# Self-attention with the work between its scores in a new order, x split one step ahead, and each stack read by one load of 112 partitions

### What is the reference?

```python
qkv = x @ qkv_w.T + qkv_b
qkv = jnp.transpose(qkv.reshape(B, N, 3, H, hd), (2, 0, 3, 1, 4))
q, k, v = (qkv[0], qkv[1], qkv[2])
...
q = q * cos + _rotate_half(q) * sin
k = k * cos + _rotate_half(k) * sin
attn = jnp.einsum('abhqd,abhkd->abhqk', q, k) * scale
attn = jax.nn.softmax(attn, axis=-1)
out = jnp.einsum('abhqk,bhkd->abhqd', attn, v)
```

### What was edited?

The work between scores goes to the odd heads: MT1 and QK0 after head 1, the last outputs of the sequence before after 3, QK1 after 5, outputs 0, 1, 2 after 7, 11, 15, V and MT0 after 9, QT and KT after 13. ScalarE's and VectorE's parts follow in the same places. x of sequence i + 3 is split in step i, by ScalarE at head 12 and by GpSimd after the rotary sums; before, x of sequence i + 2 was split at the start of step i. The stacks in DRAM have 64 rows for each half in place of 48, the 16 spare rows of the first half are filled with ones once, and a stack is read by one transfer of 112 rows in place of two of 48.

```diff
+            def spare_rows():
+
+                sp.wait_ge(stacks_ones, 1)
+                for par in range(2):
+                    for kind in range(2):
+                        sp.dma_start(stacks_dram[par, kind, 0, ROWS:SIDE, :],
+                                     k_stack[0][0:SIDE - ROWS].rearrange("r s t -> r (s t)").bitcast(F32)).then_inc(spare_rows_out, 16)
...
                     for kind, stack in ((0, q_stack), (1, k_stack)):
-                        for c in range(2):
-                            sp.dma_start(stack[l.n % STACKS][SIDE * c:SIDE * c + ROWS].rearrange("r s t -> r (s t)").bitcast(F32),
-                                         stacks_dram[l.par, kind, c]).then_inc(stack_in[l.n % STACKS], 16)
+                        sp.dma_start(stack[l.n % STACKS][0:SIDE + ROWS].rearrange("r s t -> r (s t)").bitcast(F32),
+                                     stacks_dram[l.par, kind].rearrange("c r n -> (c r) n")[0:SIDE + ROWS]
+                                     ).then_inc(stack_in[l.n % STACKS], 16)
...
                 for n in range(H):
                     scores(s, t, n)
-                    if n == 0 and t.inside():
+                    if n == 1 and t.inside():
                         maxima_turned(i, "MT1", 1, t)
-                    if n == 1 and x.inside():
-                        outputs(i, x, GROUPS - 1)
                     if n == 1 and p.inside():
                         qk(i, 0, p)
-                    if n == 4 and p.inside():
+                    if n == 3 and x.inside():
+                        outputs(i, x, GROUPS - 1)
+                    if n == 5 and p.inside():
                         qk(i, 1, p)
-                    if n == 5 and t.inside():
-                        outputs(i, t, 0)
-                    if n == 7 and p.inside():
+                    if n % GH == 3 and n > GH and t.inside():
+                        outputs(i, t, n // GH - 1)
+                    if n == 9 and p.inside():
                         fill(i, "V")
                         for q in range(TT):
                             last = product(pe, ps_g[BANK["V"]][:, q * D:(q + 1) * D],
                                            lambda l, c: x_hl[:, l, c, q * P:(q + 1) * P],
                                            lambda r, c: w_qkv[:, r, c, 2 * D:3 * D])
                         last.then_inc(full[BANK["V"]], 1)
-                    if n == 8 and s.inside():
+                    if n == 9 and s.inside():
                         maxima_turned(i, "MT0", 0, s)
-                    if n == 9 and t.inside():
-                        outputs(i, t, 1)
-                    if n == 10 and p.inside():
+                    if n == 13 and p.inside():
                         fill(i, "QT")
                         pe.wait_ge(roped, TT * p.n + TT)
                         turn(i, "QT", lambda o, m: t1[:, m, o * P:(o + 1) * P])
-                    if n == 12 and p.inside():
                         fill(i, "KT")
                         turn(i, "KT", lambda o, m: t1[:, m, D + o * P:D + (o + 1) * P])
-                    if n == 13 and t.inside():
-                        outputs(i, t, 2)
...
+            def x_parts(b, i):
+
+                act.wait_ge(xT_in[b.par], 16 * (b.n // 2 + 1))
+                if i is not None:
+                    act.wait_ge(full[BANK["V"]], use(i, "V"))
+                act.copy(x_hl[:, 0], xT[b.par][:]).then_inc(x_hi, 1)
...
                 for n in range(H):
-                    if n == 0 and p.inside():
-                        act.wait_ge(xT_in[p.par], 16 * (p.n // 2 + 1))
-                        if p.n >= 1:
-                            act.wait_ge(full[BANK["V"]], use(i - 1, "V"))
-                        act.copy(x_hl[:, 0], xT[p.par][:]).then_inc(x_hi, 1)
                     if t.inside():
                         act.wait_ge(t_full, H * t.n + n + 1)
                         if n % GH == 0 and H * t.n + n >= RING:
                             act.wait_ge(pv_done, GROUPS * t.n + n // GH - 1)
                         act.activation(probs[:, n % RING], ps_t[n % 2].rearrange("p (t q) -> p t q", t=TT),
                                        ACT.Exp).then_inc(exp_done, 1)
-                    if n == 0 and t.inside():
+                    if n == 1 and t.inside():
                         maxima_out(i, "MT1", 1, t)
-                    if n == 1 and x.inside():
-                        group_out(x, GROUPS - 1)
                     if n == 2 and 0 <= i.n - S_FIRST - 1 < S_PIECES:
                         j = i.n - S_FIRST - 1
                         act.wait_ge(s_in[j % 2], 16 * (j // 2 + 1))
                         act.copy(piece_part(0, j), s_raw[j % 2][:, 0:columns_of(j)]).then_inc(s_hi, 1)
-                    if n == 5 and t.inside():
-                        group_out(t, 0)
-                    if n == 8 and s.inside():
+                    if n == 3 and x.inside():
+                        group_out(x, GROUPS - 1)
+                    if n % GH == 3 and n > GH and t.inside():
+                        group_out(t, n // GH - 1)
+                    if n == 9 and s.inside():
                         maxima_out(i, "MT0", 0, s)
-                    if n == 9 and t.inside():
-                        group_out(t, 1)
-                    if n == 10 and p.inside():
+                    if n == 12 and (p + 1).inside() and p.inside():
+                        x_parts(p + 1, i)
+                    if n == 13 and p.inside():
                         if p.n >= 1:
                             act.wait_ge(q_out[(p - 1).par], 16 * SLOTS * ((p - 1).n // 2 + 1))
                         hi_of(i, "QT", q_hl, q_hi)
-                    if n == 12 and p.inside():
                         if p.n >= 1:
                             act.wait_ge(k_out[(p - 1).par], 16 * SLOTS * ((p - 1).n // 2 + 1))
                         hi_of(i, "KT", k_hl, k_hi)
-                    if n == 13 and t.inside():
-                        group_out(t, 2)
...
                     if n == 1 and p.inside():
                         rope(i, 0, p)
-                    if n == 4 and p.inside():
+                    if n == 5 and p.inside():
                         rope(i, 1, p)
-                    if n == 7 and p.inside():
+                    if n == 9 and p.inside():
                         bank = fetch(i, "V")
                         if x.inside():
                             dve.wait_ge(pv_done, GROUPS * (x.n + 1))
                         dve.tensor_tensor(v_aug[p.n % VS][:, :, :, 0:HD], bank.rearrange("p (t h d) -> p t h d", t=TT, d=HD),
                                           v_b.rearrange("p (h d) -> p h d", d=HD).unsqueeze(1).broadcast_to([P, TT, H, HD]),
                                           ALU.add).then_inc(read[BANK["V"]], 1)
-                    if n == 10 and p.inside():
+                    if n == 13 and p.inside():
                         lo_of(i, "QT", q_hl, q_hi, p)
-                    if n == 12 and p.inside():
                         lo_of(i, "KT", k_hl, k_hi, p)
...
+            def x_rest(b):
+                pool.wait_ge(x_hi, b.n + 1)
+                pool.tensor_tensor(x_hl[:, 1], xT[b.par][:], x_hl[:, 0].bitcast(F32), ALU.subtract).then_inc(x_lo, 1)
+
             def step(i):
                 p = i + 2
                 if p.inside():
-                    pool.wait_ge(x_hi, p.n + 1)
-                    pool.tensor_tensor(x_hl[:, 1], xT[p.par][:], x_hl[:, 0].bitcast(F32), ALU.subtract).then_inc(x_lo, 1)
                     for tile in range(TT):
                         pool.wait_ge(read[BANK[f"QK{tile}"]], use(i, f"QK{tile}"))
                         pool.tensor_tensor(t1[:, tile], t1[:, tile], t2[:, tile], ALU.add).then_inc(rope_b, 1)
@@ -786,6 +793,8 @@
                         if p.n == 0:
                             pool.wait_ge(bias_step, 2 * TT + 1 + 2 * tile + 2)
                         pool.tensor_tensor(t1[:, tile], t1[:, tile], roped_b[:, tile], ALU.add).then_inc(roped, 1)
+                    if (p + 1).inside():
+                        x_rest(p + 1)
...
-    stacks = dram("stacks", (2, 2, KC, SLOTS * HD, HALF * N))
+    stacks = dram("stacks", (2, 2, KC, SIDE, HALF * N))
```

More of the change, by code:

```diff
@@ L252, in self_attention @@
         stack_in = [sem(f"stack_in{p}") for p in range(STACKS)]
+        spare_rows_out = sem("spare_rows_out")
         m_in = [sem(f"m_in{c}") for c in range(2)]
@@ L368, in step @@
                         sp.wait_ge(stacks_ones, STACKS)
+                        sp.wait_ge(spare_rows_out, 4 * 16)
                     if l.n >= STACKS:
@@ L394, in step @@
                     if p.n >= 2:
-                        sp.wait_ge(stack_in[(p - 2).n % STACKS], 64 * ((p - 2).n // STACKS + 1))
+                        sp.wait_ge(stack_in[(p - 2).n % STACKS], 32 * ((p - 2).n // STACKS + 1))
                     parts_out(p, 0, q_hl, (0, 1, 0), q_out)
@@ L403, in step @@
                     sp.dma_start(piece_raw(j), piece_source(j)).then_inc(s_in[j % 2], 16)
```

(5 more changed lines are left out.)

### Where does the old version spend its time?

How to read it: one execution, slowest core, us unless ns; L and a number is a source line. 1 busy time by engine, 2 the same in 40 slices (tenths; PEclk the granted TensorE clock), 3 DMA queues, 4 the chain that set the end, 5 groups by cost and what they waited for, 6 DMA issues and landing times. The chain is left out here.

```text
span 961.8 us, 19423 instructions
## 1 busy us (share of the span) xinstructions
PE 834.3 (87%) x6018; PEld 669.7 (70%) x6019; DVE 630.7 (66%) x1473; ACT 473.0 (49%) x1104; POOL 406.6 (42%) x424
## 2 busy tenths in 40 slices
PE   3579899998889978699999998799979999999993
PEld 2456565555556544388888887587869999988883
DVE  5356776767757654157777776766637777838886
ACT  1125666665656657245656654234425455523443
POOL 4432343333334300367777761077750000057773
PEclk9588999989979959799999999999989999999997
DMA  2787999899998982556666641257744555534642
GB/s 76 184 226 173 246 233 242 237 253 240 236 230 200 217 229 79 84 106 138 143 142 145 138 143 66 88 197 238 244 143 139 163 167 172 164 94 132 197 130 89
DMA packets 194516, 162.65 MB, mean 169 GB/s; under 512 B 82576, under 2 KB 179472, under 8 KB 191376
## 3 DMA queue, kind: packets, MB, share of 16 engines
q1 hardware_dynamic: 177808, 134.50, 54.3%
q0 software_dynamic: 6144, 16.79, 5.3%
q10 hardware_dynamic: 10496, 10.49, 3.3%
HBM read 81.91 MB, written 75.37 MB: 164 GB/s over the span
## 5 line engine op out<-in xcount | busy, mean ns | idle before, releaser
L750 DVE TENSOR_REDUCE neg_m<-ps_s 128x2 f32<-128x512 f32 x256 | 164.7, 686 | 43.9 <-PE ps_s L444 43.8
L615 ACT ACTIVATE probs<-ps_t 128x512 f32<-128x512 f32 x256 | 145.9, 599 | 72.5 <-PE ps_t L450 68.3
L444 PE MATMUL ps_s<-k_stack,q_stack 48*128 48x256 f32 x512 | 114.6, 332 | 27.8 <-ACT probs L615 15.3
L111 PE MATMUL ps_f<-w_cross,w_sgu 128*128 128x512 f32 x552 | 133.5, 391 | 0.6 <-issue 0.6
L444 PEld LDWEIGHTS ps_s<-k_stack,q_stack 48*128 48x128 f32 x512 | 76.1, 199 | 80.9 <-issue 55.0
L2131 POOL DMA_INDIRECT w_gu<-expert_outputs,pos x64 | 65.0, 1016 | 153.8 <-DMA expert_outputs<-low 135.3
L450 PE MATMUL ps_t<-q_stack,k_stack 49*128 49x256 f32 x512 | 116.9, 336 | 2.7 <-ACT probs L615 2.7
L111 PEld LDWEIGHTS ps_f<-w_cross,w_sgu 128*128 128x128 f32 x552 | 100.8, 188 | 19.9 <-issue 0.7
L111 PE MATMUL ps_g<-w_qkv,x_hl 128*128 128x512 f32 (+1 forms) x384 | 96.2, 403 | 18.5 <-DVE w_qkv L676 11.3
L111 PEld LDWEIGHTS ps_g<-w_qkv,x_hl 128*128 128x128 f32 x384 | 70.5, 226 | 40.9 <-issue 12.4
L1705 PEld LDWEIGHTS ps_f<-w_sdn,hid_hl 128*128 128x128 f32 x576 | 74.7, 191 | 15.2 <-DVE hid_hl L1989 4.7
(11 more groups left out here) (209 smaller groups left out, 1653.8 us busy)
## 6 DMA issues: line engine op xcount, KB each, us to landing
stacks<-q_hl SPq DMA_DIRECT2D x48, 256.0 KB, 3.0
stacks<-k_hl SPq DMA_DIRECT2D x48, 256.0 KB, 4.8
q_stack<-stacks SPq DMA_DIRECT2D x32, 384.0 KB, 6.3
k_stack<-stacks SPq DMA_DIRECT2D x32, 384.0 KB, 9.5
expert_rows<-no_rows ACTq DMA_DIRECT2D x16, 640.0 KB, 5.2
low<-expert_rows SPq DMA_DIRECT2D x79, 128.0 KB, 2.1
expert_outputs<-low SPq DMA_DIRECT2D x79, 128.0 KB, 1.8
x2T_parts<-x_hl SPq DMA_DIRECT2D x32, 256.0 KB, 2.3
```

What stands on the lines that cost most here:

```text
L111: last = pe.matmul(out, lhs(l, c), rhs(r, c), start=(n == 0), stop=(n == len(todo) - 1))
L444: by_query = pe.matmul(ps_s[(H * s.n + n) % SCORES][:, k * N:(k + 1) * N], q[q_rows, slab, k * P:(k + 1) * P], kk[q_rows, slab, :], start= ...
L615: act.activation(probs[:, n % RING], ps_t[n % 2].rearrange("p (t q) -> p t q", t=TT), ACT.Exp).then_inc(exp_done, 1)
L750: dve.tensor_reduce(neg_m[c][:, :, row], ps_s[(H * s.n + n) % SCORES].rearrange("p (t k) -> p t k", t=TT), AX.X, ALU.max, negate=True).the ...
```

### What were the times without the change?

| | before |
|---|---|
| time, median of 3 runs (lowest to highest) | 962.12 us (960.13 to 970.23) |
| span of the profiled execution | 961.8 us |
| TensorE matmuls, busy | 834.3 us (87%) |
| VectorE, busy | 630.7 us (66%) |
| ScalarE, busy | 473.0 us (49%) |
| GpSimd, busy | 406.6 us (42%) |
| first and last score by query begin | 46.7 and 374.9 us |

### Did it help?

New time over old: 1.0397, so slower.

The kernel became slower: 1001.82 us (median of 4 runs, 998.62 to 1003.54) beside 966.17 us for the kernel before in the same comparison; the ratio is 1.0397, with a 95% interval of 1.0355 to 1.0439. In self-attention every engine does less in the same time, and the transfers idle for part of it.

What follows compares the result with a forecast made beforehand. It took TensorE's idle time and lowered clock as the losses in a 20.6 us self-attention step; half back, 1.7 us over some 15 full steps, made 26 us, small terms about cancelling: 937 us, range 922 to 960.

Steps and rivals of the forecast that it cites:

- The new order puts work after each second score, so that both engines can catch up.: Self-attention: work after every second score lets VectorE and ScalarE catch up on maxima and exponentials, for which TensorE idled 1.8 us a step.
- Half of two losses of TensorE: Self-attention step: half of TensorE's 1.8 us idle and 1.7 us low-clock loss returns, 1.7 us a step, 26 us in all.
- the next limit: Self-attention: VectorE, with its 0.685 us maxima, was to limit the step next; no time of its own given.
- TensorE's work was to stay the same: Self-attention step: the new order was to leave the amount of TensorE's work unchanged, a term of nothing.
- The wide loads were expected to go faster: Stack loads: 896 in place of 768 KB each, but faster over 112 partitions, so transfers would not hold the shorter step.
- The way to the other side: Wide loads at the old rate: 1.3 us more full queue a step, step grows some 0.5 us, 970 us; no own chance.
- The two small terms: Splitting x a step ahead removes a wait in the two filling steps; filling the spare rows gives about as much back.

### Why was the prediction wrong?

It forecast 937 us and a gain; the kernel took 1001.82 us against 966.17 us. The main cause is a wait that the forecast did not look for: ScalarE's copy of a piece of a later stage's weights, which stands after head 2 in 11 of the steps, now comes before its data. The transfer is issued by SyncE at the end of its program for a step, behind the writes of the queries and keys, and the change moved their transposes from heads 10 and 12 to head 13. ScalarE, which works in order, waited 50.5 us for these pieces, 5.8 us before the change; the exponentials behind the copy came late, and TensorE, with two banks for scores by key, stood: over nine full steps, each from the first write of the queries' parts to the first write of the next step, it idled 5.7 us a step, 2.0 us before. With the copy alone moved to head 8 the changed kernel took 947.0 us, 54.8 us less, and the wait was gone; the same move in the kernel before took 962.3 us beside 966.6, a ratio of 0.9932 whose interval (0.9855 to 1.0009) holds 1. With the transposes alone put back at heads 10 and 12, the waits were 20.3 us and the time 968.9 us; where those 20 us come from stays open.

Point by point:

- "The new order puts work after each second score, so that both engines can catch up." This is the step that failed: ScalarE could not catch up, because it stood in front of the copy, 4.6 us in each of 11 steps. The forecast weighed only the work between scores, and took every other wait of ScalarE as it was. The profile of before had the sign: in the step around 220 us the copy already waited 1.34 us, with its transfer issued 6.1 us before ScalarE came to it. A place with no slack left, fed by what the change moves later, was the thing to check.
- Half of two losses of TensorE, its idle time and its lower clock after waits, was to come back, 1.7 us a step. As the change came, neither did (5.7 us idle in a step beside 2.0, a mean granted clock of 0.85 beside 0.91). With the copy at head 8 both did in part. Over nine full steps a step goes from 20.9 to 18.5 us: TensorE's idle time from 2.0 to 1.6 us, its busy time from 18.8 to 16.8 us, at a mean granted clock of 0.97. Busy time times granted clock, summed over windows of 0.2 us, gives an estimate of its work at full clock: 17.0 us a step before, 16.3 us then. By that, 1.3 us of the busy time saved is the clock's and 0.7 us is less work. So the two losses gave back some 1.7 us, the size forecast, but with the wide loads only: with two loads for each stack a step takes 20.0 us and TensorE idles 2.6 us of it. What TensorE's scores waited for in nine full steps, before, then with the copy at head 8, then with the copy at head 8 and two loads for each stack:

```profile
L444 PE MATMUL ps_s<-k_stack,q_stack 48*128 48x256 f32 x289 | 63.9, 321 | 11.6 <-ACT probs L615 10.4 <-DMA q_stack<-m_rows 0.8 <-DVE neg_m L750 0.4
```

```profile
L455 PE MATMUL ps_s<-k_stack,q_stack 48*128 48x256 f32 x288 | 59.5, 315 | 13.8 <-DMA q_stack<-m_rows 6.5 <-DVE neg_m L756 3.4 <-issue 2.1
```

```profile
L453 PE MATMUL ps_s<-k_stack,q_stack 48*128 48x256 f32 x288 | 61.4, 324 | 23.4 <-DMA q_stack<-m_rows 14.5 <-DVE neg_m L754 5.0 <-issue 2.9
```

  The waits for the exponentials went, as forecast; waits for the rows of the maxima, which a transfer brings into the stacks, came in their place. VectorE was not the next limit: with the copy at head 8 it is busy 78% of these steps, TensorE 91%.
- TensorE's work was to stay the same. The same estimate has it 0.7 us a step shorter, and a part of that can be read off the timelines, though no run isolates it: each unbroken run of scores has a cost of its own, and the new order has other work in 8 places of a step, not 10. In the kernel before, the scores of a single head between two other pieces of work take from 201.33 to 201.77 us, 0.44 us, and those of two heads in a row from 202.77 to 203.44, 0.67 us, not 0.88:

```profile
201.33 0.38 PE L444 MATMUL ps_s<-k_stack,q_stack 48*128 48x256 f32 x1
...
201.77 1.07 PE L466 MATMUL ps_o<-probs,low 128*32 128x256 f32 x16
202.77 0.38 PE L444 MATMUL ps_s<-k_stack,q_stack 48*128 48x256 f32 x1
...
203.44 1.70 PE L111 MATMUL ps_g<-w_qkv,x_hl 128*128 128x256 f32 x12
```

  Each run of scores so costs 0.21 us beside its scores, and two runs fewer are an estimated 0.4 us a step. The forecast put this term at nothing.
- The wide loads were expected to go faster, not to burden the transfers. That was right, and they carry the gain: with the copy at head 8, two loads of 48 rows for each stack took 963.9 us and one of 112 rows 947.0 us. With the narrow loads the new order is worth nothing (963.9 us beside 962.3 us for the kernel before with the same move). The wide loads in the old order were not run, so whether they need the new one stays open. In the whole run TensorE's scores wait 26.5 us for the rows of the maxima with the narrow loads and 11.2 us with the wide ones. The Trainium skill, on the page "SBUF — State Buffer", section "Door 1: The DMA port swizzle", says that DMA bandwidth depends on how many of 16 ports the partitions reach; by its table partitions 0 to 47 reach 8 of them and 0 to 111 all 16. The two runs agree in direction: over nine full steps the transfers moved 275 GB/s at a share of 0.89 with the wide loads, and 239 GB/s at 0.93 with the narrow ones.
- The way to the other side that the forecast named was late transfers in a full queue, at 970 us. The kind was right, a transfer that comes late; the transfer, the engine that stood for it and the size were not. The queue was not full: over nine full steps its share was 0.69, 0.93 before.
- The two small terms, the split of x one step ahead and the filling of the spare rows, were not taken apart by any run.

The clock made the wait dearer: in one step of the changed kernel TensorE ran 6.6 us at a granted clock of 0.50 after 5.6 us without matmuls. After shorter gaps it fell as well (0.66 over 5 us in the kernel before). No run holds the clock fixed, but the traces give an estimate: with the copy after head 2 and after head 8 TensorE runs the same instructions, and over nine full steps it is busy 18.4 us of a step at a mean granted clock of 0.85 and 16.8 us at 0.97. So of the 5.7 us by which the step shrinks, some 1.6 us are the clock's and 4.1 us are idle time.

### What carries over to other kernels?

When work moves later in a pipelined step, follow what is issued behind it on the same queue, and find who reads that next: an in-order engine that comes to a copy before its data holds up everything behind the copy, here 4.6 us a step for a piece that no one needed until a later stage. List the waits of before that are short but not zero; they mark the places without slack. Compare whole steps of one kind: a fixed stretch of time holds other steps once a kernel has become faster. And take a change apart before judging it: one line made this one 2% faster than the kernel before (interval 1.3 to 2.8%) where as it came it was 4% slower.

### What did the runs show of the hardware?

Issuing transfers took time of its own. The writes of the keys' parts took SyncE a median of 570 ns each to issue before and 1229 ns after, for the same 256 KB:

```profile
L319 SPq DMA_DIRECT2D stacks<-k_hl x48: 359/570/1312, 30.5 to 340.9; - x48
```

```profile
L328 SPq DMA_DIRECT2D stacks<-k_hl x48: 495/1229/1683, 30.6 to 377.7; - x48
```

Three of them so delay the piece's transfer by some 2 us more. ScalarE issues a 640 KB clearing of the experts' rows at about the same time. In the changed kernel it went out ahead of the keys' writes: at 204.44 us in one step, where these three writes began at 205.43 and took 3.84 us. With the transposes back at heads 10 and 12 it went out behind them in five of the six steps between 150 and 270 us, and there the three writes took 1.41 or 1.42 us (in the sixth step 3.01), as in this one:

```profile
198.72 1.41 SPq L328 DMA_DIRECT2D stacks<-k_hl  x3
200.19 0.42 ACTq L617 DMA_DIRECT2D expert_rows<-no_rows  x1
```

That points to the clearing, but no run moved it alone. The Trainium skill, on the page "DMA: Bandwidth & Descriptors", section "Issuing engines are not separate DMA queues", calls the time to initiate a transfer "usually small relative to the DMA itself"; here the three writes of that step took 3.84 us to issue, beside a median of 5.0 us from issue to landing, so it was not small.
